# Turned attention scores in 64-row products, scores beside the subtractions, and the attention's result added to x by GpSimd from ScalarE's copy

## The diff under test

Queries and keys are laid out anew, so that the two sets of part pairs of a head lie in 64 neighbouring rows. A turned score is then one product of 64 rows instead of two of 32. In the layers without a mask the scores now alternate with the subtractions, not with the second turned products; in the masked layers they stand alone ahead of the masks. Each load of a group is made by 5 or 7 DMAs instead of 4, each store by 2 instead of 1. The projection's result is copied from PSUM by ScalarE, GpSimd adds the copy to x, and VectorE takes the statistics one iteration later.

```diff
@@ -238,7 +238,7 @@
     QUERY, KEY = 0, 1
     RING, OPS = 3, 4
     SLOTS = (((0, 0), (0, 1), (1, 2), (1, 2)), ((0, 2), (1, 2), (0, 0), (1, 1)))
-    EARLY = 4
+    LOADS, EARLY = (5, 7), 4
 
     def __init__(self, nc, c, layer, own):
         self.layer = layer
@@ -248,7 +248,7 @@
         landed = semaphores(nc, c, f"t{layer}", "q0 q1 q2 k0 k1 k2")
         self.landed = (landed[0:3], landed[3:6])
         self.rings = tuple(scratch(nc, own, f"t{layer}", dict(
-            q=([P, self.RING, 2, 4, GN], BF16), k=([P, self.RING, 2, 4, GN], BF16))))
+            q=([P, self.RING, 8 * GN], BF16), k=([P, self.RING, 8 * GN], BF16))))
         spare = c.gates.rearrange("p t e -> p (t e)")
         self.pieces = spare[:, 0:3 * GN].bitcast(BF16).rearrange("p (b s n) -> p b s n", b=2, s=3)
         self.rest = spare[:, 3 * GN:4 * GN]
...
@@ -278,20 +278,26 @@
 
     side, g = s.jobs[n]
     sp.wait_ge(s.made, s.OPS * (n + 1))
-    sp.dma_start(c.thirds[side][g].rearrange("s m j n -> (m j) s n"), s.pieces[:, n % 2]).then_inc(s.stored[n % 2], 16)
+    for b in range(2):
+        sp.dma_start(c.thirds[side][g, b].rearrange("s d (w n) -> (d w) s n", n=GN), s.pieces[64 * b:64 * b + 64, n % 2]
+                     ).then_inc(s.stored[n % 2], 16)
 
 
 def thirds_load(nc, c, s, sp, n, turned_jobs=None):
 
     side, g = s.jobs[n]
-    sp.wait_ge(s.stored[n % 2], 16 * (n // 2 + 1))
+    sp.wait_ge(s.stored[n % 2], 32 * (n // 2 + 1))
     if g >= s.RING:
         sp.wait_ge(turned_jobs, 4 * GT * (g - s.RING + 1))
-    parts = c.thirds[side][g].rearrange("s m j n -> m s (j n)")
-    for k, (a, b) in enumerate(s.SLOTS[side]):
-        pair = parts[:, a:b + 1:b - a] if b > a else parts[:, a:a + 1].to_broadcast([32, 2, 4 * GN])
-        sp.dma_start(s.rings[side][k::4, g % s.RING].rearrange("p a j n -> p a (j n)"), pair
-                     ).then_inc(s.landed[side][g % s.RING], 16)
+    table, ring, landed = c.thirds[side][g], s.rings[side][:, g % s.RING], s.landed[side][g % s.RING]
+    for k, (first, second) in enumerate(s.SLOTS[side]):
+        if second == first + 1:
+            sp.dma_start(ring[k::4], table[:, first:second + 1].rearrange("b s d f -> b (s d) f")).then_inc(landed, 16)
+        else:
+            for b in range(2):
+                pair = (table[b, first:second + 1:second - first] if second > first
+                        else table[b, first:first + 1].to_broadcast([2, HD, 8 * GN]))
+                sp.dma_start(ring[64 * b + k:64 * b + 64:4], pair).then_inc(landed, 16)
 
 
 def project(nc, c, layer, own):
@@ -449,10 +455,10 @@
     scale = 1.0 if layer == 0 else float(1 / np.sqrt(np.float32(HD)))
     causal, masked = layer == 0, layer in (0, 2)
     (scores, maxed, hi_ready, parts_ready, mt_psum, mt_ready, st_psum, exp_ready, vx_ready,
-     pv_psum, pv_ready, back_psum, rd_ready, n_ready, at_psum, at_ready, y_psum, bo_added, x_ready,
+     pv_psum, pv_ready, back_psum, rd_ready, n_ready, at_psum, at_ready, y_psum, y_kept, bo_added, x_ready,
      stats_ready, links) = semaphores(
         nc, c, f"a{layer}",
-        "s max hi parts mtp mt st exp vx pvp pv back rd n atp at y bo x bn link")
+        "s max hi parts mtp mt st exp vx pvp pv back rd n atp at y yk bo x bn link")
     wo = c.wa[:, layer, 3, :]
     score_bank, turned_bank = c.bank[0:3], c.bank[3:6]
     pv = c.bank[6][:, 0:2 * P].rearrange("p (a q) -> p a q", a=2)
@@ -464,22 +470,28 @@
 
     SCORE_ROWS, TURNED_ROWS = (0, 1, 2, 3), (2, 3, 0, 1)
     thirds = c.pieces
-    queries, keys = thirds.rings
+    queries, keys = (ring.rearrange("p g (a j n) -> p g a j n", a=2, j=4) for ring in thirds.rings)
 
     def live(t):
         return 0 <= t < NT
 
-    def rows(r):
-        return slice(32 * r, 32 * r + 32)
+    def both(r):
+        return slice(64 * (r % 2), 64 * (r % 2) + 64)
+
+    def first(r):
+        return slice(64 * (r % 2), 64 * (r % 2) + 32)
+
+    def second(r):
+        return slice(64 * (r % 2) + 32, 64 * (r % 2) + 64)
 
     def within(t):
         return slice(t % GT * P, t % GT * P + P)
 
     with nc.Block() as block:
-        pt, m, mt, pvs, rd, an, at_sb, half_mean = scratch(nc, own, f"a{layer}", dict(
-            pt=([P, 2, H, P], F32), m=([P, 2, H], F32), mt=([P, 2, P], BF16),
-            pvs=([P, 2, 2, P], F32), rd=([P, 2, H], F32), an=([P, 2, P], F32), at=([P, 2, P], F32),
-            hm=([P, 2, NT], F32)))
+        ys, pt, m, mt, pvs, rd, an, at_sb = scratch(nc, own, f"a{layer}", dict(
+            ys=([P, 1, P], F32), pt=([P, 2, H, P], F32), m=([P, 2, H], F32), mt=([P, 2, P], BF16),
+            pvs=([P, 2, 2, P], F32), rd=([P, 2, H], F32), an=([P, 2, P], F32), at=([P, 2, P], F32)))
+        half_mean = an[:, 0, 0:2 * NT].rearrange("p (a t) -> p a t", a=2)
 
         @block.sync
         def _(sp):
@@ -493,22 +505,25 @@
         def _(pe):
 
             def score_head(t, n, j):
-                job, r, g = 4 * t + n, rows(SCORE_ROWS[n]), t // GT
-                if n == 0 and j == 0 and t % GT == 0:
-                    for landed in thirds.landed:
-                        pe.wait_ge(landed[g % 3], 16 * 4 * (g // 3 + 1))
+                job, r, g = 4 * t + n, SCORE_ROWS[n], t // GT
                 if j == 0 and job >= 3:
                     pe.wait_ge(maxed, job - 2)
-                return nc.tensor.matmul(score_bank[job % 3][:, j * P:(j + 1) * P], queries[r, g % 3, 0, j, within(t)],
-                                        keys[r, g % 3, 0, j, within(t)], start=j == 0, stop=not masked and j == 3)
-
-            def turned_head(t, n, j, half):
-                job, r, g = 4 * t + n, rows(TURNED_ROWS[n]), t // GT
-                if j == 0 and half == 0 and job >= 3:
+                return nc.tensor.matmul(score_bank[job % 3][:, j * P:(j + 1) * P], queries[first(r), g % 3, r // 2, j, within(t)],
+                                        keys[first(r), g % 3, r // 2, j, within(t)], start=j == 0, stop=not masked and j == 3)
+
+            def turned_head(t, n, j):
+                job, r, g = 4 * t + n, TURNED_ROWS[n], t // GT
+                if j == 0 and job >= 3:
                     pe.wait_ge(exp_ready, job - 2)
-                nc.tensor.matmul(turned_bank[job % 3][:, j * P:(j + 1) * P], keys[r, g % 3, half, j, within(t)],
-                                 queries[r, g % 3, half, j, within(t)], start=half == 0 and j == 0,
-                                 stop=False)
+                nc.tensor.matmul(turned_bank[job % 3][:, j * P:(j + 1) * P], keys[both(r), g % 3, r // 2, j, within(t)],
+                                 queries[both(r), g % 3, r // 2, j, within(t)], start=j == 0, stop=False)
+
+            def minus_head(t, n, j):
+                job, r = 4 * t + n, TURNED_ROWS[n]
+                last = nc.tensor.matmul(turned_bank[job % 3][:, j * P:(j + 1) * P], c.minus[second(r), 4 * (r // 2) + j, :],
+                                        mt[second(r), t % 2, :], start=False, stop=j == 3)
+                if j == 3:
+                    last.then_inc(st_psum, 1)
 
             def masks(s, r, bank, side, stop):
                 if causal:
@@ -520,37 +535,38 @@
             def fill(s, st, half):
 
                 jobs = (2 * half, 2 * half + 1)
+                if half == 0 and live(s) and s % GT == 0:
+                    for landed, loads in zip(thirds.landed, thirds.LOADS):
+                        pe.wait_ge(landed[s // GT % 3], 16 * loads * (s // GT // 3 + 1))
                 if live(st):
                     for j in range(4):
                         for n in jobs:
-                            turned_head(st, n, j, 0)
+                            turned_head(st, n, j)
+                if not masked and live(st) and half == 0:
+                    pe.wait_ge(mt_ready, st + 1)
                 for j in range(4):
                     for n in jobs:
-                        if live(st):
-                            turned_head(st, n, j, 1)
                         if live(s):
                             last = score_head(s, n, j)
                             if j == 3 and not masked:
                                 last.then_inc(scores, 1)
+                        if live(st) and not masked:
+                            minus_head(st, n, j)
                 if masked:
                     for k in range(4):
                         for n in jobs:
                             if live(s):
-                                last = masks(k, rows(SCORE_ROWS[n]), score_bank[(4 * s + n) % 3], 0, k == 3)
+                                last = masks(k, first(SCORE_ROWS[n]), score_bank[(4 * s + n) % 3], 0, k == 3)
                                 if k == 3:
                                     last.then_inc(scores, 1)
                             if live(st):
-                                masks(k, rows(TURNED_ROWS[n]), turned_bank[(4 * st + n) % 3], 1, False)
-                if live(st):
-                    if half == 0:
-                        pe.wait_ge(mt_ready, st + 1)
```

(65 more changed lines are left out.)

## What the kernel has to compute

```python
q = (x_normed @ Wq.T + bq).reshape(B, T, 16, 8).transpose(0, 2, 1, 3)
k = (ctx @ Wk.T + bk).reshape(B, T, 16, 8).transpose(0, 2, 1, 3)
v = (ctx @ Wv.T + bv).reshape(B, T, 16, 8).transpose(0, 2, 1, 3)
scores = jnp.einsum("bhqd,bhkd->bhqk", q, k) * scale      # masked in layers 0 and 2
out = jnp.einsum("bhqk,bhkd->bhqd", jax.nn.softmax(scores, axis=-1), v)
x = x + out.transpose(0, 2, 1, 3).reshape(B, T, 128) @ Wo.T + bo
```

## Where the time went without the edit

| | |
|---|---|
| time, median of 3 runs | 1379.86 us (1375.98 to 1382.46) |
| profiled execution: its own time | 1372.67 us |
| profiled execution: span | 1370.9 us |
| TensorE matmul busy | 1057.7 us (77%), x17759 |
| VectorE busy | 883.1 us (64%) |
| ScalarE busy | 662.9 us (48%) |
| GpSimd busy | 545.5 us (40%) |
| turned products, 32 rows (L509) | x4096 |
| scores (L502), subtractions (L550), both 32 rows | x2048 each |
| maxima on VectorE (L619) | x512, 683 ns each |
| exponentials on ScalarE (L661) | x512, 601 ns each |
| queue q8, instructions | 144 packets, 2.36 MB |

### Its profile

The page is one execution under the profiler, slowest core; times in us unless marked ns, Lnnn a source line. Parts: engine busy times, 40 slices in busy tenths (PEclk is TensorE's granted clock), DMA queues, the critical chain, the costliest instruction groups (busy, mean ns, idle before and its releaser), DMA issues. The chain is left out here.

```text
span 1370.9 us, 45252 instructions
## 1 busy us (share of the span) xinstructions
PE 1057.7 (77%) x17759; PEld 805.2 (59%) x17759; DVE 883.1 (64%) x2194; ACT 662.9 (48%) x1633; POOL 545.5 (40%) x997
## 2 busy tenths in 40 slices
PE   5698897999769997799807999984689974776640
PEld 4377786566447776489803777763368764444430
DVE  5677776555849886643364566757679857973325
ACT  4366575222448785166602455552558774442210
POOL 2566420100457620442164455210577410367860
PEclk9799999999969998899956899997789985885555
DMA  7654401910346503033215443201556421503338
GB/s 227 191 174 150 151 5 35 311 37 1 108 161 219 196 4 140 27 95 87 73 42 193 147 133 127 77 3 62 170 182 200 134 60 49 215 13 53 51 38 306
DMA packets 116638, 159.28 MB, mean 116 GB/s; under 512 B 15632, under 2 KB 93520, under 8 KB 115664
## 3 DMA queue, kind: packets, MB, share of 16 engines
q1 hardware_dynamic: 108240, 146.97, 32.4%
q0 software_dynamic: 8192, 9.45, 3.5%
HBM read 106.76 MB, written 49.59 MB: 114 GB/s over the span
## 5 line engine op out<-in xcount | busy, mean ns | idle before, releaser
L619 DVE TENSOR_REDUCE a_m<-psum 128x4 f32<-128x512 f32 x512 | 328.7, 683 | 138.2 <-PE psum L517 65.5
L661 ACT ACTIVATE a_pt<-psum 128x512 f32<-128x512 f32 x512 | 294.2, 601 | 164.7 <-PE psum L550 160.9
L509 PE MATMUL psum<-t_q,t_k 32*128 32x128 bf16 x4096 | 173.6, 221 | 6.7 <-ACT a_pt L661 3.4
L509 PEld LDWEIGHTS psum<-t_q,t_k 32*128 32x128 bf16 x4096 | 124.5, 95 | 55.4 <-issue 33.6
L559 PE MATMUL psum<-a_pt,v_x 128*32 128x128 f32 x4096 | 146.5, 282 | 6.3 <-issue 5.3
L502 PE MATMUL psum<-t_k,t_q 32*128 32x128 bf16 x2048 | 117.1, 226 | 34.6 <-PEq L311 20.6
L559 PEld LDWEIGHTS psum<-a_pt,v_x 128*32 128x32 f32 x4096 | 108.5, 112 | 23.1 <-issue 9.6
L706 POOL CAST max_parts<-a_m 128x16 bf16<-128x16 f32 x128 | 25.2, 197 | 233.5 <-DVE a_m L619 233.4
L550 PE MATMUL psum<-a_mt,minus_sb 32*128 32x128 bf16 x2048 | 107.7, 220 | 2.4 <-issue 2.1
L502 PEld LDWEIGHTS psum<-t_k,t_q 32*128 32x128 bf16 x2048 | 75.0, 93 | 38.9 <-issue 25.5
L550 PEld LDWEIGHTS psum<-a_mt,minus_sb 32*128 32x128 bf16 x2048 | 78.8, 96 | 17.1 <-issue 4.3
(11 more groups left out here) (282 smaller groups left out, 2580.4 us busy)
## 6 DMA issues: line engine op xcount, KB each, us to landing
t_k<-thirds SPq DMA_DIRECT2D x128, 256.0 KB, 3.8
t_q<-thirds SPq DMA_DIRECT2D x128, 256.0 KB, 4.1
thirds<-gates SPq DMA_DIRECT2D x64, 384.0 KB, 3.2
sum_rows<-zero_row SPq DMA_DIRECT2D x1, 8448.0 KB, 30.7
end_sums<-sum_rows SPq DMA_DIRECT2D x16, 512.0 KB, 10.4
w_up<-in_f_up SPq DMA_DIRECT2D x1, 4096.0 KB, 16.6
slots_x<-zero_row SPq DMA_DIRECT2D x2, 1536.0 KB, 9.9
e_xb<-slots_x SPq DMA_DIRECT2D x48, 64.0 KB
```

The lines of the kernel that those rows point to most:

```text
L509: nc.tensor.matmul(turned_bank[job % 3][:, j * P:(j + 1) * P], keys[r, g % 3, half, j, within(t)], queries[r, g % 3, half, j, within(t)], ...
L619: nc.vector.reduce_max(m[:, t % 2, 4 * r:4 * r + 4], score_bank[job % 3].rearrange("p (h k) -> p h k", h=4), AX).then_inc(maxed, 1)
L661: nc.scalar.activation(pt[:, t % 2, 4 * r:4 * r + 4, :].rearrange("p h q -> p (h q)"), turned_bank[job % 3], ACT.Exp, scale=scale).then_in ...
```

## Measured

Change in run time: +60.9%.

The changed kernel takes 2221.61 us (median, 2219.55 to 2224.79); beside it the kernel before took 1381.16 us. The ratio is 1.609 (95% interval 1.604 to 1.615): it is 61% slower. The profiled execution spans 2219.1 us, against 1370.9.

What follows compares the result with a forecast made beforehand. It took VectorE to bound layers 1 and 3, TensorE layer 2, and TensorE's instruction arrival layer 0. Savings of 19 + 11 + 1 - 3 = 28 us gave 1352 us, between 1332 and 1368.

Steps and rivals of the forecast that it cites:

- The extra DMA issues cost some 3 us: At each layer's end and in the loads: the detour through two engines and extra DMA issues together cost some 3 us.
- The way in which it might end slower: Attention loops: GpSimd, waiting for ScalarE's copy, delivers maxima's parts late; subtractions stall 0.2 us in 64 tiles, 1393 us; slower 0.04.
- 11 us in layer 0: Layer 0's attention loop, limited by TensorE's instruction arrival: an eighth fewer instructions, counted as 0.35 us a tile, saves 11 us.
- 0.3 us a tile in layers 1 and 3, 19 us: Attention loops of layers 1 and 3, paced by VectorE, which loses the addition: 0.3 us saved in each of 64 tiles, 19 us.
- 1 us in layer 2: Layer 2's attention loop, TensorE full: removed products were overlapped with scores that now run by themselves, so only 1 us saved.

## Looking back

### Why the prediction was wrong

The prediction was 1352 us with a saving of 28; the kernel took 2221.6, 61% more than the 1381.2 before. The main cause is that the new loads of queries and keys run on 2 of the 16 DMA engines. The new DRAM layout puts the two halves of the rows in front, and the loads are written with a leading dimension of 2. The runs show it in four ways. In the changed kernel, while every compute engine idles, the DMA share is 0.13 of 16 engines, with two packets under way at 52 GB/s. The kernel before, with a dimension of 2 put in front of its loads (which were split in two for it, as was the store), took 2233.5 us. The changed kernel with nothing but its loads rewritten, into 24 for four tiles that begin with 8 or 16 rows, took 1508.8. With four loads of 32 rows a job (the queries or the keys of four tiles) it took 1362.4, 1.7% less than the kernel before beside it; in that form the smallest products of parts are not the ones that the reference's form needs.

By the Trainium skill, page "DMA: Bandwidth & Descriptors", section "Why a DMA increments its semaphore by 16 and not by 1", a copy issued from SP is spread over the largest number of engines, up to 16, that divides the outermost dimension larger than 1 of both its patterns. The traces agree: 2.1 of the 16 engines were busy in a window with a 2 in front, 13.8 in one with 32 rows.

Step by step:

- **"The extra DMA issues cost some 3 us", together with the longer way at each layer's end.** This is the step that failed. The loads were priced by their number, 5 and 7 for 4, and not by how each pattern is spread over the DMA engines. The 2.10 MB of a group of four tiles take 39.6 us on two engines (8192 bytes in 309 ns each), where the four tiles of the old kernel took 15 to 21 us in all. All four attention loops fell to that pace, 294 to 301 us each in place of 117 to 164: 645 us. The stretches ahead of the loops, in which the first groups are loaded, grew by 203 more. The term may be too small apart from that: with four loads of 32 rows and 4 stores a job, where the changed kernel has 2, the stretches ahead of the loops were still 17 us longer than before, and with 24 smaller loads for four tiles 74 us. The changed kernel's own number of loads and stores, on more engines, was not tried.
- **How a slow load stopped engines that need no load.** The next group's stores are issued behind these loads on the same queue: they landed after 10.8 us (median) instead of 3.2. GpSimd waits for a store before it makes the next parts, in all 499.5 us, and in its program the maxima's parts and the additions stand behind that wait. The rows in which GpSimd, ScalarE, TensorE and VectorE wait for one another, up to 453 us each, are best read as this one wait, seen from four sides.
- **The way in which it might end slower: GpSimd late because of ScalarE's copy, 1393 us.** It did end slower, but by another mechanism. The old kernel, which has no such copy or addition, waits for stores just as long once its loads begin with a 2 (490.8 us), and with four loads of 32 rows the kernels with the addition on GpSimd and on VectorE took 1362.4 and 1361.9 us.
- **11 us in layer 0.** With four loads of 32 rows a job that loop went from 141.9 to 131.9 us, 10.0 saved. The reason given, TensorE's instructions arriving too slowly, isn't settled: in the kernel before the same loop was 10.3 us shorter when only its later loads were left out, so the transfers have a part in those holes. Without these loads in either kernel the change still shortened the loop by 8.3 us (131.6 to 123.3).
- **0.3 us a tile in layers 1 and 3, 19 us, because VectorE sets the pace there.** Measured with the four loads of 32 rows 6.0 and 5.4 us, 0.18 us a tile, and the reason fails in part. With the addition put back on VectorE 6.6 of these 11.4 us remain, and the whole kernel is no slower. Of the rest, 4.8 us, the move of the addition loses 4.4 again in layer 0. In the window that the prediction read TensorE was fuller than VectorE (19.18 against 18.77 of 20 us), and in layer 1 it stayed so after the change (57.53 against 55.71 of 60). ScalarE also took on a copy of 282 ns and GpSimd an addition of 455 ns, for which 350 had been estimated from a quarter of the larger one. Without the later loads the change gained nothing in these two layers (113.3 against 113.2 us, 115.0 against 112.9). What bounds them is not shown.
- **1 us in layer 2.** Measured 2.1: TensorE is full there with either set of products (100.00 of 100 us in a window of either kernel).

With the loads spread as before, then, the saving was 23.5 us in the loops and 1.7% between the medians (interval 1.3 to 2.2%), near the 28 us foretold. The nearness is in part luck: the term for layers 1 and 3 was too large by 8 us and its reason not borne out, and in the profiled executions, one of each kernel, the stretches outside the loops took 18.6 of the 23.5 us back. Why the medians, 1385.7 and 1362.4 us, lie further apart than these two executions is open; the profiled one of the kernel before, 1372.7 us, was faster than all of its runs beside the median of 1385.7. Either way the saving is at most 3% of the 848 us that the loads cost.

### What to carry to other kernels

When a change of layout touches a DMA, look at the first dimension larger than 1 of both patterns before counting bytes or issues: a leading 2 there kept the copies of this kernel to 2 of 16 engines. If the DMA share of a stall stands still at a few sixteenths (0.13 for 2 engines), suspect the shape of the copy; here loads with 32 rows in front brought the time back. Cutting such a load into many costs in another place: 24 loads of 8 or 16 rows and 4 stores for four tiles gave 1508.8 us, four loads of 32 rows a job gave 1362.4.

### What the runs showed of the hardware that was not expected

- A copy with a leading 2 ran at 52 GB/s, two packets at a time, whether its packets had 8192 bytes (309 ns) or 4096 (159 ns); with 32 rows in front the kernel before reached 278 GB/s in a window in which it loads the same data.
- Issuing copies one behind another from SP took 0.67 us each in the mean (24 loads of 8 or 16 rows and 4 stores), and these 28, with the waits between them, took about 21 us for four tiles and set the pace of three of the four loops.
- GpSimd's addition of 128x128 floats took 455 ns and one of 128x512 took 1269 ns, so a quarter of the elements took 0.36 of the time.
- Left without work, TensorE's granted clock stood at 0.50 in the stalls, the 1.2 GHz level, and the mean of the execution fell from 0.856 to 0.712. With the loads of 32 rows it was 0.847 again, so the lower clock is read here as a result of the waiting and not as its cause.
